# Where two search rounds of VectorE stand against the products of the fourth and fifth slot

### What does this kernel compute?

```python
# b = 4, n = 256 tokens, d = 64
sim = jnp.einsum('bhnd,bhmd->bnm', Q, K) / (jnp.sqrt(jnp.float32(d)) * H)
k = max(1, int(n * TOP_K_RATIO))                       # 76
threshold = jax.lax.top_k(sim, k)[0][:, :, -1:]
A_learned = jax.nn.sigmoid(sim) * (sim >= threshold)
A_learned = (A_learned + jnp.swapaxes(A_learned, -1, -2)) * 0.5
x = x + jnp.tanh(g_xattn[0]) * ((1.0 - gamma) * layernorm(x) + gamma * A_learned)

x2 = layernorm(x)                                      # 8 experts of width 176, 2 chosen
g = jnp.einsum('bsh,ehi->besi', x2, w_gate)
u = jnp.einsum('bsh,ehi->besi', x2, w_up)
expert_out = jnp.einsum('besi,eih->besh', jax.nn.silu(g) * u, w_down)
moe_out = jnp.einsum('besh,bse->bsh', expert_out, combine)
shared_out = (jax.nn.silu(x2 @ sw_gate) * (x2 @ sw_up)) @ sw_down
x = x + jnp.tanh(g_ffn[0]) * (moe_out + shared_out * shared_gate)
```

### Which lines change?

In slots 3 and 4 (the fourth and the fifth) of the batches that have a search to do, the call of `topk_rounds` moves from ahead of `hidden(s)` to behind it, where it stands for slots 0 to 2 already. The rounds of each slot stay the same.

```diff
                     route_first(g)
                     route_second(g)
-                if 2 < m < 5 and b < NB:
-                    topk_rounds(b, *TOPK_DONE[m:m + 2])
                 if m == 7 and b < NB:
                     finish_x2(b)
...
                 hidden(s)
...
                 if m == 1 and g >= 1:
                     add_shared(g - 1)
-                if m <= 2 and b < NB:
+                if m < 5 and b < NB:
                     topk_rounds(b, *TOPK_DONE[m:m + 2])
                 if m == 5 and b < NB:
                     adjacency(b)
```

### What does the profiler show before the change?

How to read it: one execution, slowest core, us unless ns; L and a number is a source line. 1 busy time by engine, 2 the same in 40 slices (tenths; PEclk the granted TensorE clock), 3 DMA queues, 4 the chain that set the end, 5 groups by cost and what they waited for, 6 DMA issues and landing times.

```text
span 178.1 us, 3579 instructions
## 1 busy us (share of the span) xinstructions
PE 165.8 (93%) x1316; PEld 154.5 (87%) x1317; DVE 132.6 (74%) x436; ACT 72.6 (41%) x133; POOL 83.7 (47%) x88
## 2 busy tenths in 40 slices
PE   7959478999999999999999999999999999999992
PEld 2434138999999999998999999998999999999991
DVE  0699987899977998999779997999487733333343
ACT  3499603854445353321342633302544143222240
POOL 2599829799399422540434214602543023333320
PEclk9995799999999999999999999999999999999998
DMA  4999742540000000400000003100000013000001
GB/s 141 297 404 305 230 123 70 169 88 4 0 0 4 6 0 0 90 3 0 4 0 2 4 0 48 40 4 0 0 4 2 0 20 72 2 4 0 0 0 59
DMA packets 4881, 9.77 MB, mean 55 GB/s; under 512 B 480, under 2 KB 3120, under 8 KB 4864
## 3 DMA queue, kind: packets, MB, share of 16 engines
q1 hardware_dynamic: 4816, 9.47, 18.1%
q0 software_dynamic: 48, 0.08, 0.1%
HBM read 7.98 MB, written 1.05 MB: 51 GB/s over the span
## 4 chain that ended last, share of the span: by engine, by line
PE 70%; DVE 25%; issue 2%; ACT 1%; POOL 1%; DVEq 0%; POOLq 0%
PE gate L348 22%; PE down L386 21%; PE up L348 19%; DVE work L594 9%; DVE top L590 8%; PE gate L395 2%; DVE xs L731 1%; DVE h L708 1%; DVE h L699 1%; PE misc L302 1%; PE misc L318 1%; PE misc L316 1%; PE misc L294 1%; ACT silu_sb L501 1%; PE up L277 1%
## 5 line engine op out<-in xcount | busy, mean ns | idle before, releaser
L810 POOL TENSOR_TENSOR h_lo<-h,h_hi 128x512 fp32r<-128x512 f32 x32 | 41.4, 1294 | 77.3 <-ACT h_hi L512 77.3
L512 ACT ACTIVATE h_hi<-h 128x512 fp32r<-128x512 f32 (+1 forms) x36 | 21.9, 608 | 48.4 <-DVE h L708 39.7
L348 PE MATMUL gate<-yT_hi,w_hi 128*128 128x256 f32 x136 | 36.0, 288 | 1.2 <-DVE h L708 0.6
L348 PE MATMUL gate<-yT_hi,w_lo 128*128 128x256 f32 x136 | 34.5, 278 | 0.0
L699 DVE TENSOR_TENSOR h<-gate,c_sb 128x512 f32<-128x512 f32 (+1 forms) x24 | 15.4, 642 | 22.9 <-ACT gate L499 20.9
L348 PE MATMUL up<-yT_hi,w_hi 128*128 128x256 f32 x128 | 32.3, 277 | 0.0
L348 PE MATMUL up<-yT_hi,w_lo 128*128 128x256 f32 x128 | 32.3, 277 | 0.0
L386 PE MATMUL down<-w_hi,h_hi 128*128 128x256 f32 x128 | 31.9, 283 | 0.0
L386 PE MATMUL down<-w_lo,h_hi 128*128 128x256 f32 x128 | 31.7, 281 | 0.0
L805 POOL TENSOR_TENSOR w_lo<-raw,w_hi 128x1024 fp32r<-128x1024 f32 (+1 forms) x13 | 29.8, 2301 | 1.0 <-DVE y L628 0.9
L348 PEld LDWEIGHTS gate<-yT_hi,w_hi 128*128 128x128 f32 x136 | 25.6, 188 | 2.1 <-issue 2.0
(11 more groups left out here) (126 smaller groups left out, 249.7 us busy)
## 6 DMA issues: line engine op xcount, KB each, us to landing
raw<-wpack SPq DMA_DIRECT2D x12, 512.0 KB, 4.4
xs<-x SPq DMA_DIRECT2D x4, 256.0 KB, 6.9
out<-xs SPq DMA_DIRECT2D x8, 128.0 KB, 2.1
c_sb<-cT SPq DMA_DIRECT2D x4, 128.0 KB
raw<-wpack SPq DMA_DIRECT2D x1, 256.0 KB, 2.6
qk_sb<-qk_in SPq DMA_DIRECT2D x1, 192.0 KB, 5.5
qk_sb<-qk_in SPq DMA_DIRECT2D x1, 96.0 KB, 2.5
const_sb<-const POOLq DMA_DIRECT2D x1, 80.0 KB, 3.6
```

The costliest lines, as they stand in the source:

```text
L348: last = pe.matmul(dst[s % 2][:, q * NTOK:(q + 1) * NTOK], w[:, wk], y_part[:, g, k * NTOK:(k + 1) * NTOK], start=(y_part is yT_hi and k = ...
L512: act.activation(h_hi[rows, s % 3, 0:cols], h32[rows, s % 2, 0:cols], ACT.Copy).then_inc(hhi_done, 1)
L810: pool.tensor_tensor(h_lo[:, s % 3, :], h32[:, s % 2, :], h_hi[:, s % 3, :].bitcast(F32), ALU.subtract).then_inc(hlo_done, 1)
```

### How fast was the old version?

| what | value |
|---|---|
| time, median of 3 runs | 179.52 us (179.48 to 181.35) |
| the profiled execution: time, span | 179.87 us, 178.1 us |
| PE busy | 165.8 us, 93% |
| DVE busy | 132.6 us, 74% |
| ACT busy | 72.6 us, 41% |
| POOL busy | 83.7 us, 47% |
| chain that ended last | PE 70%, DVE 25%, issue 2% |

### What was predicted before the run?

TensorE was taken to bound the stretch changed. Savings of 0.70 us in the second and third batch each, 0.38 in the first, none in the fourth gave 1.8 us; with 0.1 us allowed, 179.5 became 177.8 us, range 177.2 to 178.9.

### Did it help?

Change in run time: -0.84%.

| | before | after |
|---|---|---|
| time, median of 22 runs each | 179.87 us (179.11 to 181.35) | 178.20 us (177.40 to 179.73) |
| ratio of the times, 95% interval | | 0.9916, 0.9892 to 0.9940 |
| profiled execution: time, span | 179.87 us, 178.1 us | 177.72 us, 175.9 us |
| chain that ended last | PE 70%, DVE 25%, issue 2% | PE 89%, DVE 9%, issue 0% |

A forecast was written before the change was run, and what follows sets the result against it.

The forecast's parts named there:

- its three outcomes: Time of the whole kernel: faster by over 1% chance 0.43, within 1% 0.53, slower by over 1% 0.04.
- 1.18 us gap ahead of the sixth slot's products: VectorE's idle time before the sixth slot's products, which start at 88.67 us; the moved rounds should fit there.
- The other outcome that it named: Rounds behind the fifth slot's products delay later work: two 0.70 us waits in each of three batches, 181.6 us.
- price for filling TensorE's pipeline again: TensorE's slot that begins with the wait lasts 4.39 us against 4.16 unhindered: 0.23 us too much.

### Why was the prediction right, and the one term that was off?

**The main cause.** Before the change, VectorE did four search rounds in one block between the products of the third and the fourth slot. TensorE waited for the fourth slot's products at the start of the sixth slot's gate products in each of the three batches that have a search: in the second batch they ended at 84.07 us, and gate products that stand 0.48 us behind the last down products in the slot before stood 0.95 us behind them. The change takes two rounds, 2.9 us, out of their way, and the wait is gone: in the second batch they now end 2.55 us before TensorE starts. Moving the fourth slot's rounds alone gave the whole gain (177.69 us against 179.84 on the same chip), moving the fifth slot's alone none (180.06). In the old order one round less ahead of these products took the wait away as well (178.05), and one round more made it longer, and the kernel 3.8 us slower (183.50).

**The measured sum.** By the starts in the timeline, the sixth slot's gate products began 0.32, 0.48 and 0.46 us too late in the three batches (the last from a slot of 4.62 us, 116.71 to 121.33, against 4.16 after, 115.11 to 119.27), and the slot that began with the wait was 0.07, 0.08 and 0.09 us too long. Together that is 1.50 us; the runs gave 1.51 (1.08 to 1.94). From the start of the first slot's gate products to that of the last slot's the two traces differ by 1.62 us. 0.25 us of that lie in the first three slots, which took 11.06 to 11.31 us in the six traces with or without a wait later, and behind them the difference is 1.37 us (1.50 us if the kernel with only the fifth slot's rounds moved, which waits too, stands in for the one before). So the sum of the waits is known to one or two tenths of a microsecond and not to the hundredth.

The forecast was 1.8 us by its sum and 177.8 us as the time; the median is 178.20, inside its range of 177.2 to 178.9. Most of these 0.4 us are not an error of the sum: the forecast started from 179.5, the median of three runs, and 22 runs gave 179.87. From 179.5 to 177.8 it named a gain of 1.7 us, and 1.51 was measured. Of its three outcomes the one that came, a change within 1%, had a chance of 0.53.

**That nothing would be given back later.** The prediction held that the moved rounds fit in the 1.18 us gap ahead of the sixth slot's products. They did: that idle time is gone, those products start at 86.38 us after the change, and a gap of 1.85 us stands one slot later. The rounds were 2.0 us long and the gap 1.18 us; they fit because the fifth slot's products came early too, so that ScalarE no longer did silu of the sixth slot behind the split of the fifth slot's result (silu started 0.54 us behind it at 88.06 us before, and at 85.64 us, with TensorE's products, after). The prediction had put the end of the fifth slot's products at 85.4 us and that of the rounds at 87.5 us on the old trace's scale; with the 1.03 us added by which the new trace is ahead there (79.58 against 78.55) they came at 85.4 and 87.4. But it did not say why the products could then start without a wait. The other outcome that it named, that the moved rounds make later products late and cost two such waits in each batch, 181.6 us, did not come in any kernel. Even in the kernel in which only the fourth slot's rounds moved, with four rounds between the fourth and the fifth slot's products, there were still 0.42 us to spare.

**The term that was off.** The prediction added to each wait a price for filling TensorE's pipeline again, 0.23 us: "the slot that begins with it 4.39 us, 0.23 us too much". It is 0.07 to 0.09 us, and it lies in the first product, which is followed after 0.19 to 0.20 us (84.21 to 84.41) where the next ones are after 0.11 to 0.12. The step mixed two starts: in the chain of waits an item of TensorE starts where the item before it is taken to end, in the timeline where the trace has it start. Without a wait the chain is later; before the change it has the first batch's seventh slot at 51.62 us, the timeline at 51.46. Behind a wait both say the same, 47.23. So a slot measured in the chain from a wait to a start without one gets 0.16 us too much. For the first batch the error cancelled, by luck, because the slot before the wait, 42.92 to 47.23 in the chain, came out as much too short; in the timeline it is 42.76 to 47.23, 4.47 us. So 0.38 us was forecast there and 0.39 measured. For the second and the third batch, where the wait came from the timeline and only the refill from the chain, nothing cancelled: 0.70 us each was forecast, 0.56 and 0.55 measured. That makes the sum 0.3 us too large.

The Trainium skill, "Perfetto Trace Analysis", section "Tensor Engine Instruction (MATMUL, LD_WEIGHTS)", says that the profiler starts a matmul at its prefetch and that the end is an estimate from its size. This trace fits that: matmuls recorded with 0.28 us start every 0.11 to 0.12 us, so the recorded ends lie behind the starts of the next ones. The lengths above are therefore taken from starts alone.

**The two traces overstate the gain.** The profiled executions lie 2.15 us apart (179.87 and 177.72), the runs 1.51. Of the difference, 0.53 us stand ahead of the first gate products (27.28 against 26.75 us), where the change does nothing; in the other executions traced those started at 27.09, 27.11, 27.21 and 28.51 us.

### What carries over to other kernels?

Work that fills an engine's gaps belongs behind the instruction that another engine waits for, and what an order costs is read from the one place where the busy engine starts late, as the distance to its normal start. Half a change can do all of it: before moving several pieces, see which one ends the wait, and how much slack the next one leaves (here 2.55 us for the fourth slot's products and 0.42 us for the fifth slot's when only the former were freed). The length of an idle gap is no measure of the room in it: the gap of 1.18 us took 2.0 us of rounds, since what ended it was itself waiting for the work that came earlier. Lengths are taken from starts of one view; a start in the chain and one in the timeline do not subtract.

### What did the runs show of the hardware?

The start of the program moved by up to 1.76 us from execution to execution with the same code ahead of it: the first gate products began between 26.75 and 28.51 us. The chain of waits of the execution after the change, from the start, shows TensorE's first idle-filling products (line 395):

```profile
1.18 3.14 PE gate L395 x7
...
4.94 0.75 PE gate L395 x3
```

and the chain of the kernel with only the fifth slot's rounds moved:

```profile
1.17 3.17 PE gate L395 x7
...
5.49 1.39 PE gate L395 x3
```

After the same seven idle-filling products of 512 columns, 0.45 us each, three more took 0.25 us each in one execution and 0.46 us each in the other: 2.0 against 1.1 columns per nanosecond, which is near the two levels of 2.4 and 1.2 GHz. The granted clock in the records is 1.00 in both for this stretch, so the level at the very start is seen in the durations and not in that figure. The search of the first batch, which no expert products of TensorE overlap, then began at 6.36 us in the one and at 8.07 us in the other.

A high mean granted clock went with a long time here: five of the 22 runs after the change have 0.999 or 1.000 and took 179.45 to 179.73 us, the other 17 have 0.949 to 0.981 and took 177.40 to 178.76. Two traces show where such a mean comes from. In the execution after the change the mean is 0.958, above all because the granted clock was 0.50 (the level of 1.2 GHz) from 12 to 21 us, during the first batch's search. In the execution that began late it was 1.00 there, the mean is 0.996, and its 181.08 us are 1.0 us above the median of its kernel. That the five runs also began late is not shown, since only profiled executions left a trace.
